# Softmax denominators of the second attention on quarters of the TensorE array, their inverses spread by transfers

### Which function is being tuned?

```python
def _L1_attn_ref(query, mask, q_w, q_b, k_w, k_b, v_w, v_b, out_w, out_b):
    b, s, d = query.shape
    h = N_HEADS                      # 16 heads of 64, d = 1024, s = 2048
    dh = d // h
    scale = math.sqrt(dh)
    q = _split_heads(query @ q_w.T + q_b, h) / scale
    k = _split_heads(query @ k_w.T + k_b, h)
    v = _split_heads(query @ v_w.T + v_b, h)
    scores = jnp.einsum('bhqd,bhkd->bhqk', q, k)
    attn = jax.nn.softmax(scores.astype(jnp.float32), axis=-1).astype(query.dtype)
    ctx = jnp.einsum('bhqk,bhkd->bhqd', attn, v)
    ctx = ctx.transpose(0, 2, 1, 3).reshape(b, s, d)
    return ctx @ out_w.T + out_b
```

### Which lines change?

The two 64-column matmuls with ones of a step become four 32-column matmuls, one for each quarter of the array, each over 256 queries of one head. They run for two steps at a time, behind the products. One bank of 256 columns then holds all denominators of a group, 32 equal rows for each quarter. VectorE copies only the numerators, and inverts the denominators in two parts instead of four, out of PSUM. Eight transfers by SyncE then spread the inverses over the rows of `rB`, which the multiplication reads. There are five exponential buffers instead of four, and ScalarE waits for the ones instead of the products.

```diff
-    k.acc1 = R.take("acc1", 128, 1024, F32)
-    k.rden = R.take("rden", 128, 512, F32)
+    k.acc1 = R.take("acc1", 128, 512, F32)
+    k.rB = R.take("rB", 128, 512, F32)
...
+    k.rden = R.take("rden", 128, 256, F32)
...
-NP1 = 4
+NP1 = 5
 LAG1 = 2
...
+def l1_ones_at():
+    at = [[] for _ in range(64 + LAG1 + 1)]
+    for i in range(0, 64, 2):
+        at[i + 3 + (1 if i % 16 == 0 else 0)] += [i, i + 1]
+    return at
+
+def l1_norms_at():
+    at, todo, pv_at = [], [], l1_pv_at()
+    for n in range(64 * 8 + 16):
+        j, i = divmod(n, 64)
+        ended = []
+        if j and i <= LAG1:
+            ended += [4 * (j - 1) + x // 16 for x in pv_at[64 + i] if x % 16 == 15]
+        if j < 8:
+            ended += [4 * j + x // 16 for x in pv_at[i] if x % 16 == 15]
+        parts = []
+        for g in ended:
+            parts.append((g, 0))
+            todo += [(g, 1), (g, 2), None, None, None, (g, 3), (g, 4)]
+        if todo and not ended:
+            x = todo.pop(0)
+            parts += [x] if x else []
+        at.append(parts)
+    return at
...
 def l1_sync(e, k):
...
+    def spread(g):
+        e.wait_ge(k.s["v_rc"], 2 * g + 2)
+        if g:
+            e.wait_ge(k.s["v_nr"], g)
+        for q in range(4):
+            for half in range(2):
+                row = 64 * (q // 2) + 32 * half
+                e.dma_start(out=k.rB[row:row + 32, (q % 2) * 256:(q % 2 + 1) * 256],
+                            in_=k.rden[32 * q:32 * q + 32, :]).then_inc(k.s["d_rb"], 16)
+
+    piece(0)
+    piece(1)
+    for n, parts in enumerate(l1_norms_at()):
+        for g, part in parts:
+            if part == 2:
+                spread(g)
+        i = l1_piece_at(n)
+        if i is not None and i + 2 < 128:
+            piece(i + 2)
...
 def l1_tensor(e, k):
...
         p = k.pbuf1[n % NP1]
         for hh in range(2):
-            e.matmul(k.psB[hh * 64:(hh + 1) * 64, 0:512],
-                     l1_value(k, kc, j * 128 + hh * 64, 64),
-                     p[:, hh * 512:(hh + 1) * 512], start=(kc == 0), stop=(kc == 15))
-        for hh in range(2):
-            mm = e.matmul(k.psB[hh * 64:(hh + 1) * 64, 512:1024], k.ones64[:],
+            mm = e.matmul(k.psB[hh * 64:(hh + 1) * 64, 0:512],
+                          l1_value(k, kc, j * 128 + hh * 64, 64),
                           p[:, hh * 512:(hh + 1) * 512], start=(kc == 0), stop=(kc == 15))
         mm.then_inc(k.s["t_pv1"], 1)
+
+    def denominators(j, i):
+        n, b, kc = 64 * j + i, i // 16, i % 16
+        if kc == 0 and n:
+            e.wait_ge(k.s["v_rc"], 2 * (4 * j + b))
+        p = k.pbuf1[n % NP1]
+        for q in range(4):
+            mm = e.matmul(k.psB[32 * q:32 * q + 32, 512:768], k.ones64[:, 0:32], p[:, q * 256:(q + 1) * 256],
+                          start=(kc == 0), stop=(kc == 15))
+        mm.then_inc(k.s["t_on"], 1)
...
             for x in pv_at[i]:
                 product(j, x)
+            if j and i <= LAG1:
+                for x in ones_at[64 + i]:
+                    denominators(j - 1, x)
+            for x in ones_at[i]:
+                denominators(j, x)
...
 def l1_vector(e, k):
...
         if part == 0:
             e.wait_ge(k.s["t_pv1"], 16 * (g + 1))
             if g:
                 e.wait_ge(k.s["v_at"], g)
-            e.tensor_copy(k.acc1[:], k.psB[:, 0:1024]).then_inc(k.s["v_cp"], 1)
-        elif part <= 4:
+            e.tensor_copy(k.acc1[:], k.psB[:, 0:512]).then_inc(k.s["v_cp"], 1)
+        elif part <= 2:
+            e.wait_ge(k.s["t_on"], 16 * (g + 1))
+            if g:
+                e.wait_ge(k.s["d_rb"], 128 * g)
+            c = (part - 1) * 128
+            e.reciprocal(k.rden[:, c:c + 128], k.psB[:, 512 + c:640 + c]).then_inc(k.s["v_rc"], 1)
+        elif part == 3:
+            e.wait_ge(k.s["d_rb"], 128 * (g + 1))
             e.wait_ge(k.s["v_cp"], g + 1)
-            c = (part - 1) * 128
-            e.reciprocal(k.rden[:, c:c + 128], k.acc1[:, 512 + c:640 + c]).then_inc(k.s["v_rc"], 1)
-        elif part == 5:
-            e.wait_ge(k.s["v_rc"], 4 * g + 4)
-            e.tensor_tensor(k.acc1[:, 0:512], k.acc1[:, 0:512], k.rden[:], ALU.mult).then_inc(k.s["v_nr"], 1)
+            e.tensor_tensor(k.acc1[:], k.acc1[:], k.rB[:], ALU.mult).then_inc(k.s["v_nr"], 1)
...
 def l1_scalar(e, k):
...
         if n >= NP1:
-            e.wait_ge(k.s["t_pv1"], n - NP1 + 1)
+            e.wait_ge(k.s["t_on"], n - NP1 + 1)
```

More of the change, by code:

```diff
@@ L94 @@
         "v_cl v_i a_i t_i a_pre v_bn0 v_mx0 g_l0 g_n0 v_rt "
-        "v_ps v_pa g_pp g_pn a_pn v_xa v_xs v_xg g_q g_ln a_tp v_ob g_ob v_al g_lt a_t1 a_lv v_nr v_qb ").split()
+        "v_ps v_pa g_pp g_pn a_pn v_xa v_xs v_xg g_q g_ln a_tp v_ob g_ob v_al g_lt a_t1 a_lv v_nr v_qb t_on d_rb ").split()
 def allocate(nc, k):
@@ L1412, in l1_pv_at, with l1_piece_at @@
     return at
+def l1_ones_at():
[20 more added lines that the diff above has]
+        at.append(parts)
+    assert not todo
+    return at
+def l1_piece_at(n):
+    j, i = divmod(n, 64)
+    if j < 7:
+        return 16 * j + i // 4 if i % 4 == 3 else None
+    return 112 + i // 2 if j == 7 and i % 2 and i < 32 else None
 def l1_tile(n):
@@ L1496, in l1_sync, with piece @@
     e.wait_ge(k.s["t_tp"], LN_BASE["ln1"] + NT)
-    for i in range(128):
+    def piece(i):
         if i >= 2:
@@ L1618, in l1_tensor @@
     e.wait_ge(k.s["a_lv"], 32)
-    fill, pv_at = l1_fill(), l1_pv_at()
+    fill, pv_at, ones_at = l1_fill(), l1_pv_at(), l1_ones_at()
     def scores(j, i):
@@ L1675, in l1_tensor @@
             product(7, x)
+        for x in ones_at[64 + i]:
+            denominators(7, x)
 def l1_vector(e, k):
@@ L1735, in norm @@
                 e.wait_ge(k.s["v_at"], g)
-            e.tensor_copy(k.acc1[:], k.psB[:, 0:1024]).then_inc(k.s["v_cp"], 1)
-        elif part <= 4:
-            e.wait_ge(k.s["v_cp"], g + 1)
-            c = (part - 1) * 128
-            e.reciprocal(k.rden[:, c:c + 128], k.acc1[:, 512 + c:640 + c]).then_inc(k.s["v_rc"], 1)
-        elif part == 5:
-            e.wait_ge(k.s["v_rc"], 4 * g + 4)
-            e.tensor_tensor(k.acc1[:, 0:512], k.acc1[:, 0:512], k.rden[:], ALU.mult).then_inc(k.s["v_nr"], 1)
+            e.tensor_copy(k.acc1[:], k.psB[:, 0:512]).then_inc(k.s["v_cp"], 1)
[7 more added lines that the diff above has]
+            e.wait_ge(k.s["d_rb"], 128 * (g + 1))
+            e.wait_ge(k.s["v_cp"], g + 1)
+            e.tensor_tensor(k.acc1[:], k.acc1[:], k.rB[:], ALU.mult).then_inc(k.s["v_nr"], 1)
         else:
             e.wait_ge(k.s["v_nr"], g + 1)
-            e.tensor_scalar(k.attn1[:, j * S + b * 512: j * S + (b + 1) * 512], k.acc1[:, 0:512],
+            e.tensor_scalar(k.attn1[:, j * S + b * 512: j * S + (b + 1) * 512], k.acc1[:],
                             k.vb8[:, j:j + 1], None, ALU.add).then_inc(k.s["v_at"], 1)
@@ L1780, in bias_part @@
             e.tensor_tensor(k.obr[:], k.obr[:], k.obh[:], ALU.subtract).then_inc(vo, 1)
-    fill, pv_at, sq_at = l1_fill(), l1_pv_at(), l1_squares()
-    todo = []
+    fill, sq_at, norms_at = l1_fill(), l1_squares(), l1_norms_at()
     for j in range(8):
         for i in range(64):
[L1786 to L1790, removed]
+            for g, part in norms_at[64 * j + i]:
+                if part == 0:
+                    norm(g, part)
             if j < 7:
@@ L1798, in l1_vector @@
                     square(j + 1, x)
[L1799 to L1802, removed]
+            for g, part in norms_at[64 * j + i]:
+                if part:
+                    norm(g, part)
+            if l1_piece_at(64 * j + i) is not None:
+                piece(l1_piece_at(64 * j + i))
             if j == 7:
-                if i % 2 and i < 32:
-                    piece(112 + i // 2)
                 if i == 41:
@@ L1812, in l1_vector @@
                     bias_part((i - 34) // 2)
-    norm(31, 0)
-    for part in range(1, 7):
-        norm(31, part)
+    for parts in norms_at[512:]:
+        for g, part in parts:
+            norm(g, part)
 def l1_scalar(e, k):
```

### Where does the old version spend its time?

How to read it: one execution, slowest core, us unless ns; L and a number is a source line. 1 busy time by engine, 2 the same in 40 slices (tenths; PEclk the granted TensorE clock), 3 DMA queues, 4 the chain that set the end, 5 groups by cost and what they waited for, 6 DMA issues and landing times.

```text
span 2478.6 us, 37996 instructions; the slowest of 8 cores (2465.6 to 2478.6 us)
## 1 busy us (share of the span) xinstructions
PE 2165.1 (87%) x11934; PEld 845.3 (34%) x12069; DVE 1316.8 (53%) x2168; ACT 1369.6 (55%) x1387; POOL 346.0 (14%) x658
## 2 busy tenths in 40 slices
PE   2678888888699996899889999999988889999994
PEld 1322222222344442444433333333323344444442
DVE  2467767667776236311525665666566677545213
ACT  1247666775466323410538999999885466017302
POOL 2100000001432112000300000000003552121002
PEclk9799999999899999999999999999999999999997
DMA  8120000014067761122012122222150156732223
GB/s 185 30 54 20 16 16 20 22 33 153 9 202 221 231 179 51 52 78 68 10 31 65 52 69 65 67 71 65 52 129 18 53 181 215 239 129 77 77 72 148
DMA packets 138151, 218.42 MB, mean 88 GB/s; under 512 B 31876, under 2 KB 69540, under 8 KB 137960
## 3 DMA queue, kind: packets, MB, share of 16 engines
q1 hardware_dynamic: 101400, 168.27, 22.9%
q0 software_dynamic: 36560, 47.72, 8.0%
HBM read 180.56 MB, written 41.94 MB: 90 GB/s over the span
## 4 chain that ended last, share of the span: by engine, by line
PE 65%; DVE 11%; issue 8%; ACT 7%; POOL 4%; DMA 4%; DVEq 0%; ACTq 0%; POOLq 0%; SPq 0%
PE psA L1101 9%; PE psB L1137 9%; PE psA L1137 9%; PE psB L1583 5%; PE psA L1630 5%; PE psB L1101 4%; PE psB L1642 4%; PE psA L719 4%; PE psB L1646 4%; ACT pbuf L903 3%; PE psB L738 2%; DMA w_krsb<-w_krs 2%; PE psB L742 2%; PE psA L708 2%; PE psA L674 1%
## 5 line engine op out<-in xcount | busy, mean ns | idle before, releaser
L1844 ACT ACTIVATE pbuf<-psA,negb 128x1024 bf16<-128x1024 f32 x512 | 550.1, 1121 | 62.8 <-PE psA L1630 51.2
L903 ACT ACTIVATE pbuf<-psA,nb 128x1024 bf16<-128x1024 f32 (+1 forms) x320 | 300.9, 985 | 112.9 <-PE psA L719 110.3
L1101 PE MATMUL psA<-xT,wb 128*128 128x512 bf16 x1379 | 319.0, 386 | 28.8 <-DVE hscr L1279 11.8
L1137 PE MATMUL psA<-wb,hbuf 128*128 128x512 bf16 x1002 | 264.0, 381 | 2.4 <-DVE s_ss L1303 1.3
L1137 PE MATMUL psB<-wb,hbuf 128*128 128x512 bf16 x1006 | 264.1, 381 | 1.1
L1642 PE MATMUL psB<-pbuf,v_km 128*64 128x512 bf16 x1024 | 201.9, 388 | 8.0 <-DVE acc L1736 3.8
L1630 PE MATMUL psA<-qpair,kpair 64*128 64x512 bf16 x1024 | 201.6, 389 | 6.4 <-ACT pbuf L1844 2.5
L1101 PEld LDWEIGHTS psA<-xT,wb 128*128 128x128 bf16 x1408 | 138.5, 99 | 198.4 <-issue 43.2
L1646 PE MATMUL psB<-pbuf,ones 128*64 128x512 bf16 x1024 | 199.4, 382 | 0.0
L829 DVE TENSOR_SCALAR pbuf<-pbuf 128x1024 bf16<-128x1024 bf16 (+1 forms) x320 | 118.7, 372 | 109.8 <-ACT pbuf L903 109.6
L1101 PE MATMUL psB<-xT,wb 128*128 128x512 bf16 x624 | 146.8, 385 | 10.0 <-DVE hscr L1279 5.1
(11 more groups left out here) (222 smaller groups left out, 2947.5 us busy)
## 6 DMA issues: line engine op xcount, KB each, us to landing
wq_scr<-wb POOLq DMA_DIRECT2D x128, 256.0 KB, 5.5
wb<-wq_scr SPq DMA_DIRECT2D x128, 256.0 KB, 2.7
wraw<-w1t SPq DMA_DIRECT2D x32, 512.0 KB, 6.6
wraw<-w2t SPq DMA_DIRECT2D x32, 512.0 KB, 6.9
al_wf<-wupt SPq DMA_DIRECT2D x64, 256.0 KB, 2.8
al_wf<-wdnt SPq DMA_DIRECT2D x64, 256.0 KB, 2.6
wraw<-wupt SPq DMA_DIRECT2D x32, 512.0 KB, 5.0
wraw<-wdnt SPq DMA_DIRECT2D x32, 512.0 KB, 5.7
```

The lines of the kernel that those rows point to most:

```text
L903: e.activation(k.pbuf[it.e % NP0][:].rearrange("p (h c) -> p h c", c=512)[:, :, it.off:512], slot.rearrange("p (h c) -> p h c", c=512)[:, ...
L1101: mm = e.matmul(ff_pair(k, hc)[:, th * 512:(th + 1) * 512], f.wb[(p * 64 + 2 * hg + c // 4) % NW][:, (c % 4) * 256 + hx * 128:(c % 4) * 25 ...
L1137: return e.matmul(ff_bank(k, tt), f.hbuf[:, hc * 1024 + tt * 128:hc * 1024 + (tt + 1) * 128], w[:, (hc % 2) * 512:(hc % 2 + 1) * 512], sta ...
L1844: e.activation(k.pbuf1[n % NP1][:], k.psA[:, (n % 2) * 1024:(n % 2 + 1) * 1024], AF.Exp, scale=1.0, bias=k.negb[j % 2][:]).then_inc(k.s["a ...
```

### What were the times without the change?

| | before |
|---|---|
| median of three runs | 2475.18 us |
| the profiled execution's own time | 2480.17 us |
| its span, slowest core | 2478.6 us |
| spans of the 8 cores | 2465.6 to 2478.6 us |
| TensorE busy, of the span | 2165.1 us (87%) |
| VectorE busy | 1316.8 us (53%) |
| ScalarE busy | 1369.6 us (55%) |
| scores of the second attention (L1630), first and last start | 1276.7 and 1880.0 us |
| exponentials of the second attention (L1844), median of one | 1114 ns |
| copies out of PSUM (L1736), count and mean | 32, 1224 ns |
| reciprocals (L1740), count and mean | 128, 921 ns |

### What happened to the run time?

The edit cost 2.6% of the run time.

The changed kernel is slower: the ratio to the kernel before is 1.0257, with a 95% interval of 1.0228 to 1.0287. Two of its four runs count (2536.42 and 2541.46 us); in the other two the cores of one die ran at a lower clock than those of the other, and comparisons leave them out.

The account below looks back on a forecast made before the run. TensorE's fixed order was taken to bound the first seven pairs of heads: 1.7 us saved per group, 47 us over 28 groups; 2 us lost in the last pair; 2475 - 47 + 2 = 2430 us, range 2410 to 2462 us.

Parts of the forecast that it names:

- VectorE may wait a microsecond or two for their landing. It has room for that while its PSUM banks are ahead: Second attention, each group: eight transfers issue in about 2.2 us; VectorE's wait of a microsecond or two fits its slack.
- Saved: 1.3 us: TensorE, per group: ones matmuls costing 3.4 us give way to quarter matmuls costing 2.1 us, saving 1.3 us.
- 0.4 us on the copy: Copy out of PSUM, per group: shrinks from 1.23 to 0.65 us, giving back some 0.4 us to the waiting products.
- In the last pair of heads ... I take off 2 us: Last pair of heads: no steady gain, and weight loads crowd the queues, so 2 us are allowed for waits.
- TensorE's order sets the pace in the first seven pairs of heads: Second attention: TensorE's fixed order paces these groups, 18.51 us from copy to copy, against 16.19 us that ScalarE needs.
- quarters overlap four at a time: TensorE, each step: four quarter matmuls overlap as two do and cost 0.13 us, 2.1 us per group.
- the way to slower which the forecast named: TensorE: quarters overlap only two at a time, 0.26 us per step, about 2487 us; chance of slower overall 0.10.
- fewer reciprocals are off the path: VectorE, each group: loses two of four reciprocals and half a copy, counted as no gain in time.

### Why was the prediction wrong?

The forecast was 2430 us, from a shorter chain on TensorE. The kernel took 2536.42 and 2541.46 us, because VectorE stood at the multiplication by the inverses until eight transfers had been issued and had landed, and TensorE stood behind VectorE.

**The step that failed: "VectorE may wait a microsecond or two for their landing. It has room for that while its PSUM banks are ahead".** This is the main cause of the slowdown. SyncE needs 4.94 to 6.22 us to issue the eight transfers of a group, mostly 0.59 us each; the forecast had 2.2 us, from three tiny loads issued in 0.83 us. The last lands 1.9 us after its own issue began, and VectorE waited 147.7 us in all, 4.6 us per group. In the two groups of a pair of heads whose next steps are plain projections, waits of up to 7.8 us cost nothing. In the other two a wait of 2.2 to 5.8 us was enough: there the bounds of the next heads stand among the projections, and each needs a square before it and a maximum behind it from VectorE, which stood at the multiplication. TensorE then idled, 28.9 us in six waits for squares and 19.0 us in six for maxima over 24 groups, its clock fell for some steps after, and these groups took 23.7 and 22.1 us where they had taken 19.5 and 17.2 us. The forecast gave no row for the banks being ahead in these groups. The one group that it took its rows from, from the copy at 1512.71 to that at 1531.22 us, has plain projections only, with 13 instructions on VectorE; the two groups ahead of it, with the bounds, have 21 and 22. Nor did it have a term for the clock.

The number that shows it: with the multiplication moved six steps later, and nothing else, the ratio went from 1.0257 to 0.9991 (0.9950 to 1.0033). VectorE's waits for the inverses fell from 147.7 to 13.9 us. The 24 groups between the first copy and the 25th became 60.5 us shorter: 41.0 us of that was idle time of TensorE, and 19.5 us was busy time, as the clock over them went back from 0.93 to 1.00. With two transfers of the same bytes in place of eight, which put the inverses in the wrong rows, the ratio went to 0.9939 (0.9919 to 0.9959).

**"Saved: 1.3 us" per group on the ones, and 0.4 us on the copy: too large.** The forecast put four quarter matmuls at 0.13 us per step. The trace of the kernel after, one step with them and the start of the next scores:

```profile
1511.01 0.38 PE L1704 MATMUL psB<-pbuf,v_km 128*64 128x512 bf16 x2
1511.32 0.40 PE L1716 MATMUL psB<-pbuf,ones 128*32 128x256 bf16 x8
1511.65 0.39 PE L1692 MATMUL psA<-qpair,kpair 64*128 64x512 bf16 x2
```

From the product's start it is 0.31 us to the eight quarters of two steps, and 0.33 us from there to the scores; without quarters in a step the scores come 0.31 us after the product. So two steps pay 0.33 us, 0.165 us per step. Counted over two steps from product to scores it is 0.95 us instead of 1.06 us (0.21 and 0.32 us, twice): 0.9 us per group. The copy gave 0.2 us. In the kernel before, the products behind it started 0.53 us after the scores ahead of them, in the kernel after 0.32 us, so there was no more to gain:

```profile
1513.55 0.39 PE L1630 MATMUL psA<-qpair,kpair 64*128 64x512 bf16 x2
1514.08 0.41 PE L1642 MATMUL psB<-pbuf,v_km 128*64 128x512 bf16 x2
```

```profile
1512.74 0.39 PE L1692 MATMUL psA<-qpair,kpair 64*128 64x512 bf16 x2
1513.06 0.62 PE L1704 MATMUL psB<-pbuf,v_km 128*64 128x512 bf16 x4
```

Of the 1.1 us some 0.3 us is lost again, because the first ones of a group wait for the inverses of the one before (7.0 us over 24 groups). With the multiplication later and two transfers, a pair of heads took 70.87 us instead of 73.78 us: 0.7 us per group instead of 1.7 us.

**"In the last pair of heads ... I take off 2 us": right in kind, too small.** The four groups of the last pair took 78.36 us instead of 70.25 us, 8 us more, and with the multiplication six steps later still 77.47 us. Why the loads of the weights hold VectorE longer there stays open.

**Right:** that TensorE's order sets the pace in the first seven pairs of heads (with the waits gone the groups became shorter, with ScalarE's exponentials unchanged), that quarters overlap four at a time (0.33 us for eight), so that the way to slower which the forecast named, quarters overlapping only two at a time, did not occur, and that fewer reciprocals are off the path. The way that did occur stood in the forecast as harmless.

### What carries over to other kernels?

A round trip through transfers from one engine cost, here, the issue of every one, then the landing of the last; count the issues and multiply by what a transfer of that kind takes on the issuing engine in a trace. Who waits matters less than what stands behind the waiter in program order: ask of each group of the schedule what the next engine needs from it in that time, and put the waiting instruction behind that work, which cost nothing but empty steps here. The page "DMA: Bandwidth & Descriptors" of the Trainium skill (Rules for kernel authors) says to coalesce many small transfers, and to wait for a transfer's semaphore late; the runs bear out both, with two transfers for eight (0.9939) and with the later wait (0.9991) against 1.0257.

### What did the runs show of the hardware that was not expected?

A transfer of 32 rows of 1 KB from SBUF to SBUF took SyncE 507 to 1853 ns to issue, median 591 ns; one of 128 rows took 464 to 588 ns, median 500 ns. So between these two sizes the price is per transfer and not per byte, and the smaller ones were not cheaper. A TensorE that idled for about 4 us cost more after that: in two groups in which it did, the same matmuls kept it busy for 19.28 and 17.35 us, and for 17.77 and 16.10 us in the kernel with the later multiplication, where it did not. In the first of them the granted clock was 0.50 from 1502.0 to 1504.5 us after the wait, and a pair of scores took 0.60 us instead of 0.39 us.
